# Building a graph's adjacency matrix in windows of 20 destinations and one PSUM bank a step, in place of 24 in two

**Profiler page.** One profiled execution on the slowest core, in us unless ns is written; L12 is line 12 of the kernel. 1 busy time (PEld: TensorE's weight loads), 2 busy tenths in 40 slices (PEclk: granted clock), 3 DMA queues, 4 the chain that ended last, 5 costly groups with the idle time before them and its releaser, 6 DMA issues.

```text
span 3286.7 us, 70211 instructions
## 1 busy us (share of the span) xinstructions
PE 2115.2 (64%) x19708; PEld 1418.3 (43%) x19709; DVE 1937.9 (59%) x6961; ACT 882.0 (27%) x1954; POOL 1538.4 (47%) x1618
## 2 busy tenths in 40 slices
PE   0788888887541111111111899997988888888887
PEld 0333333876541111111110899995444444444443
DVE  2787888644655545555455766666555555555555
ACT  0566666402310000000000000002444444444443
POOL 3000000002777777777776000002777777777775
PEclk9999999887655555555555999996999999999999
DMA  0000000002111111111111000001323322222222
GB/s 27 1 0 0 0 0 0 3 3 66 20 21 19 19 19 20 20 20 19 19 19 17 2 2 2 2 2 35 54 52 52 53 52 53 52 51 53 52 51 39
DMA packets 201882, 81.66 MB, mean 25 GB/s; under 512 B 147752, under 2 KB 201368, under 8 KB 201760
## 3 DMA queue, kind: packets, MB, share of 16 engines
q0 software_dynamic: 50176, 38.64, 7.4%
q1 hardware_dynamic: 151584, 41.21, 6.0%
HBM read 73.17 MB, written 6.53 MB: 24 GB/s over the span
## 4 chain that ended last, share of the span: by engine, by line
PE 37%; POOL 27%; issue 22%; DMA 5%; DVE 5%; ACT 2%; SPq 1%; POOLq 0%; DVEq 0%; ACTq 0%
POOL scr L484 16%; PE psum L588 12%; POOL adj L496 12%; PE psum L536 7%; PE psum L544 5%; DMA scr<-msg_table,scr 2%; PE psum L583 2%; DMA adj<-node_table,adj 2%; PE psum L712 1%; PE psum L706 1%; PE psum L722 1%; PE psum L728 1%; ACT adj L803 1%; PE psum L715 1%; SPq L363 1%
## 5 line engine op out<-in xcount | busy, mean ns | idle before, releaser
L484 POOL DMA_INDIRECT scr<-msg_table,scr x784 | 756.6, 965 | 946.7 <-issue 936.6
L496 POOL DMA_INDIRECT adj<-node_table,adj x784 | 749.5, 956 | 715.6 <-issue 691.4
L636 PE MATMUL psum<-scr 128*128 128x48 bf16 x2352 | 128.3, 214 | 790.5 <-DVEq L1133 790.5
L636 PEld LDWEIGHTS psum<-scr 128*128 128x128 bf16 x2352 | 102.8, 116 | 818.8 <-DVEq L1133 818.7
L588 PE MATMUL psum<-scr,adj 128*128 128x144 bf16 x6600 | 414.5, 226 | 0.0
L588 PEld LDWEIGHTS psum<-scr,adj 128*128 128x128 f16 x6600 | 412.9, 98 | 0.0
L795 ACT ACTIVATE adj<-psum 128x312 f32 (+1 forms) x784 | 320.2, 432 | 168.4 <-PE psum L544 163.5
L536 PE MATMUL psum<-scr 128*128 128x312 f16 (+1 forms) x1568 | 342.0, 301 | 11.8 <-DVE scr L1000 7.1
L998 DVE TENSOR_SCALAR scr<-iota_code,scr 128x600 f16<-128x600 f16 x784 | 259.4, 373 | 93.5 <-PE psum L536 85.4
L544 PE MATMUL psum<-adj,identh 128*128 x784 | 246.7, 315 | 66.0 <-issue 64.2
L829 ACT COPY scr<-idx_msg 128x4 uint32 (+1 forms) x196 | 37.6, 194 | 910.7 <-PE psum L636 908.7
(11 more groups left out here) (216 smaller groups left out, 3093.1 us busy)
## 6 DMA issues: line engine op xcount, KB each, us to landing
adj<-rel_rows SPq DMA_DIRECT2D x196, 128.0 KB
scr<-msg_table,scr POOLq DMA_INDIRECT x784, 2.4
adj<-node_table,adj POOLq DMA_INDIRECT x784
adj<-in_edge_attr_dram SPq DMA_DIRECT2D x390, 16.0 KB
msg_table<-scr SPq DMA_DIRECT2D x25, 192.0 KB, 1.8
node_table<-adj SPq DMA_DIRECT2D x1, 600.0 KB, 4.9
x<-in_x_dram SPq DMA_DIRECT2D x1, 576.0 KB
out_dram<-x SPq DMA_DIRECT2D x2, 288.0 KB
```

Of the source, the lines that this page charges most:

```text
L484: pool.indirect_dma_start(out=GM[:, k, t * D:(t + 1) * D], out_offset=None, in_=msg_table, in_offset=bass.IndirectOffsetOnAxis(ap=IDX[:, k ...
L496: pool.indirect_dma_start(out=G3[:, k, t, 0:D], out_offset=None, in_=node_table, in_offset=bass.IndirectOffsetOnAxis(ap=IDX3[:, k, t:t + 1 ...
L636: last = nc.tensor.matmul(psum[:, 4 + k % 2, 0:D], lhsT=OH1[:, k % 2, t, :], rhs=GP[:, k % 2, t, j, :], start=(t == 0 and j == 0), stop=(t ...
```

**Timings so far.**

| what | value |
|---|---|
| time, median of 3 runs | 3285.35 us (3279.17 to 3289.41) |
| the profiled execution, its span | 3286.7 us |
| busy over the span: TensorE, VectorE, ScalarE, GpSimd | 64%, 59%, 27%, 47% |
| write-backs (line 795) | 784, 320.2 us busy |
| VectorE from 100 to 600 us: the `OHQ` comparisons (line 998), the `OHR` ones (line 1000) | 256.7 us (776 of 784), 159.5 us (778 of 784) |
| from 400 to 600 us: busy TensorE, VectorE, ScalarE | 173.28, 159.03, 140.09 us |
| granted TensorE clock from 200 to 400 us | 0.95 |

**Computes.**

```python
_o = jnp.argsort(dst, stable=True)          # dst = 3125 * uniform**2: 16 edges a node at the dense end
src, dst = src[_o], dst[_o]
x = x + _L0_gnn_ref(src, dst, relu(layernorm(x)))   # two propagations with the normalised adjacency
x = x + _L1_gnn_ref(relu(layernorm(x)), ...)        # relational messages, gathered by edge
x = x + _L2_gnn_ref(relu(layernorm(x)), ...)        # ten propagations (Jacobi polynomials)
x = x + _L3_gnn_ref(relu(layernorm(x)), ...)        # an MLP on every edge
```

**Patch.** A window holds 20 destinations. A step has 25 x 20 = 500 columns in one of four PSUM banks in turn, with two one-hot matmuls, one identity matmul and one write-back, and a register load of the bases that stands behind both one-hot matmuls. TensorE no longer waits by itself for a bank: the identity matmul's wait covers it. The semaphore counts follow.

```diff
-WIN = 24
+WIN = 20
 QS = WIN + 2
-QH = -(-NT // 2)
-HALF = [(0, QH), (QH, NT)]
@@ TensorE
-                        pe.wait_ge(s_land, e + (2 * k + 2))
-                        for h, (q0, q1) in enumerate(HALF):
-                            for t in range(2):
-                                last = nc.tensor.matmul(psum[:, 4 + 2 * (k % 2) + h, 0:(q1 - q0) * WIN], lhsT=OHR[:, (2 * k + t) % RING, :],
-                                                        rhs=OHQ[:, (2 * k + t) % RING, q0 * WIN:q1 * WIN], start=(t == 0), stop=False)
-                            if h:
-                                last.then_inc(s_used, 1)
-                            elif k % BATCH == 0:
-                                pe.load(pe_base, base_row[0:1, bass.ds(i * UNR + k, BATCH)])
-                            b = pe.snap(pe_base[k % BATCH], min_val=0, max_val=LASTBASE)
-                            pe.wait_ge(s_land, e + (2 * k + 3 + h))
-                            nc.tensor.matmul(psum[:, 4 + 2 * (k % 2) + h, 0:(q1 - q0) * WIN], lhsT=identh2[:, :],
-                                             rhs=adj3[:, q0:q1, bass.ds(b, WIN)], start=False, stop=True).then_inc(s_built, 1)
+                        for t in range(2):
+                            last = nc.tensor.matmul(psum[:, 4 + k % 4, 0:NT * WIN], lhsT=OHR[:, (2 * k + t) % RING, :],
+                                                    rhs=OHQ[:, (2 * k + t) % RING, :], start=(t == 0), stop=False)
+                        last.then_inc(s_used, 1)
+                        if k % BATCH == 0:
+                            pe.load(pe_base, base_row[0:1, bass.ds(i * UNR + k, BATCH)])
+                        b = pe.snap(pe_base[k % BATCH], min_val=0, max_val=LASTBASE)
+                        pe.wait_ge(s_land, g + (k + 1))
+                        nc.tensor.matmul(psum[:, 4 + k % 4, 0:NT * WIN], lhsT=identh2[:, :],
+                                         rhs=adj3[:, :, bass.ds(b, WIN)], start=False, stop=True).then_inc(s_built, 1)
@@ ScalarE
-                        for h, (q0, q1) in enumerate(HALF):
-                            act.wait_ge(s_built, e + (2 * k + h + 1))
-                            nc.scalar.activation(adj3[:, q0:q1, bass.ds(b, WIN)],
-                                                 psum[:, 4 + 2 * (k % 2) + h, 0:(q1 - q0) * WIN].rearrange("p (q c) -> p q c", c=WIN),
-                                                 ACT.Copy, scale=0.5).then_inc(s_land, 1)
+                        act.wait_ge(s_built, g + (k + 1))
+                        nc.scalar.activation(adj3[:, :, bass.ds(b, WIN)], psum[:, 4 + k % 4, 0:NT * WIN].rearrange("p (q c) -> p q c", c=WIN),
+                                             ACT.Copy, scale=0.5).then_inc(s_land, 1)
```

More of the change, by code:

```diff
@@ L529, in _ @@
                     g = pe.snap(p * NH + i * UNR)
-                    e = pe.snap((p * NH + i * UNR) * 2)
                     for k in range(UNR):
                         pe.wait_ge(s_oh, g + k + 2)
-                        pe.wait_ge(s_land, e + (2 * k + 2))
-                        for h, (q0, q1) in enumerate(HALF):
-                            for t in range(2):
-                                last = nc.tensor.matmul(psum[:, 4 + 2 * (k % 2) + h, 0:(q1 - q0) * WIN], lhsT=OHR[:, (2 * k + t) % RING, :],
-                                                        rhs=OHQ[:, (2 * k + t) % RING, q0 * WIN:q1 * WIN], start=(t == 0), stop=False)
-                            if h:
-                                last.then_inc(s_used, 1)
-                            elif k % BATCH == 0:
-                                pe.load(pe_base, base_row[0:1, bass.ds(i * UNR + k, BATCH)])
-                            b = pe.snap(pe_base[k % BATCH], min_val=0, max_val=LASTBASE)
-                            pe.wait_ge(s_land, e + (2 * k + 3 + h))
-                            nc.tensor.matmul(psum[:, 4 + 2 * (k % 2) + h, 0:(q1 - q0) * WIN], lhsT=identh2[:, :],
-                                             rhs=adj3[:, q0:q1, bass.ds(b, WIN)], start=False, stop=True).then_inc(s_built, 1)
+                        for t in range(2):
[8 more added lines that the diff above has]
+                                         rhs=adj3[:, :, bass.ds(b, WIN)], start=False, stop=True).then_inc(s_built, 1)
             def transpose_pairs(turn, n, q, m0, c):
@@ L782, in _ @@
             most = act.value_load(passes[0:1, 0:1], min_val=0, max_val=N)
-            act.sem_inc(s_land, 4)
+            act.sem_inc(s_land, 1)
             act_base = [act.alloc_register(f"act_base{k}") for k in range(BATCH)]
@@ L786, in _ @@
                 with act.Fori(0, NH // UNR) as i:
-                    e = act.snap((p * NH + i * UNR) * 2)
-                    act.wait_ge(s_oh, act.snap(p * NH + i * UNR) + 2)
+                    g = act.snap(p * NH + i * UNR)
+                    act.wait_ge(s_oh, g + 2)
                     for k in range(UNR):
@@ L1001, in _ @@
                         last.then_inc(s_oh, 1)
-                dve.wait_ge(s_land, p * (2 * NH) + (2 * NH + 4))
+                dve.wait_ge(s_land, p * NH + (NH + 1))
                 vec.tensor_scalar(base_row[0:1, :], base_row[0:1, :], float(WIN), float(LASTBASE), ALU.add, ALU.min).then_inc(s_code, 1)
```

**Estimate beforehand.** The prediction took the build to be bound by a loop of dependences, not matmul columns or VectorE. Loop 86 us longer, about 11 us of stops hidden: 75 us slower and a little more, 3365 us, range 3325 to 3415 us.

**After the run.** Run time went up by 2.5%.

| kernel | time, us | build (first to last identity matmul), us |
|---|---|---|
| before | 3286.28 (4 runs) | 98.2 to 576.0: 477.8 |
| after | 3364.76 (3362.37 to 3369.82, 4 runs) | 98.1 to 657.1: 559.0 |

The ratio after to before is 1.0246, 95% interval 1.023 to 1.0261: slower by about 79 us. The profiled executions differ by 81.3 us (3368.0 less 3286.7) and the builds by 81.2 us, so all of it lies in the build.

A forecast was written before the change was run, and what follows sets the result against it.

The forecast's parts named there:

- All of the change lies in the build: Adjacency-matrix build, 392 steps in one pass, 478 us: the change acts only there, paced by a loop of dependences.
- The loop goes from 1.00 to 1.22 us: Ordinary build step: identity matmul, gap, write-back, gap grow to 0.37 + 0.12 + 0.60 + 0.13 = 1.22 us.
- 392 steps give 86 us more: Build: 392 loops of 1.22 us are 478 us, 86 more than before.
- The remaining 86 us are stops: Build before the change: 392 us are the loop, 86 us are stops, about 3.1 us at each of 28 register loads.
- The granted clock as a risk upward: TensorE: less work per microsecond could lower the granted clock (0.95 before) and make the kernel slower; no size given.
- The stops become shorter by 11 us in all: Build's register loads: stops fall where TensorE has some 0.4 us more slack, which hides about 11 us.
- A second pass: Build: a largest span of 20 or more destinations in a block adds a pass, over 500 us; held very unlikely.
- The other side: Build paced by number of instructions, VectorE next limit: about 0.95 us a step, shorter stops, 3250 us; faster given 8%.
- about 5 more for a larger matmul: Build's identity matmul: a little more than 75 us slower, should it grow by more than its small difference tells.

**Why the prediction was right.**

The main cause of the slowdown: the identity matmul of a step reads the window of the matrix that the write-back of the step before has just stored, so matmul and write-back form a loop that each step goes round once. Before, a step was two such loops of half the columns side by side, 1.00 us each. The second half's identity matmul started at 300.98 us, inside the first half's loop from 300.59 to 301.59, and its write-back stands behind the first half's (0.79 us for both, from 301.02):

```profile
300.98 0.29 PE L544 MATMUL psum<-adj,identh 128*128 x1
```

The change made it one loop of 1.24 us. With the two halves of the old kernel only made to wait for each other, nothing else, it slowed from about 3284 to 3421.69 us. With the new kernel's identity matmul freed of the wait and reading constant values at a register address (so that its sums are not kept), it took 3191.49 us in place of 3364.76.

Point by point:

- **All of the change lies in the build, which is bound by the dependence and not by columns or VectorE.** Right: the build grew by 81.2 us and the profiled span by 81.3. Busy time of TensorE's identity matmuls and ScalarE's write-backs fell, and the kernel slowed.
- **The loop goes from 1.00 to 1.22 us: matmul 0.37, gap 0.12, write-back 0.60, gap 0.13.** The mechanism held, and three of the four terms. Over the ordinary steps at the upper clock level the terms were, on average, 0.310 + 0.121 + 0.442 + 0.133 = 1.006 us before and 0.405 + 0.118 + 0.606 + 0.130 = 1.259 us after. The term that was mis-sized is the matmul: 0.06 us of growth was forecast, and it was 0.095. That forecast took its growth from the 7 ns between one-hot matmuls of 288 and 312 columns, which run close behind one another, and not from identity matmuls. Behind each other, two matmuls of 500 columns take 0.58 us and one 0.37, so a column costs about 0.42 ns at the 2.4 GHz level; 188 columns more than the 0.31 us of 312 columns make 0.39. The Trainium skill ("TensorE: Matmul & The Clock Gate", section "Single matmul latency") states (398 + N)/2.4 ns for one bf16 matmul at the warm clock, an estimate of 374 ns for 500 columns. The trace (f16) agrees with its shortest ones (382 ns), and the median is longer, 418.
- **392 steps give 86 us more.** Mis-sized: the 364 ordinary steps alone cost 94.6 us more (1.305 for 1.045 us on average), where 0.22 us each would be 80. The matmul makes 12 of the missing 14.5 us (what the other three terms were off by all but cancels), the clock 2.5. In 82 steps the write-back took 0.67 us and not 0.59; what ends these is not settled.
- **The remaining 86 us are stops, about 3.1 us at each of 28 loads.** This lumped two things. The 27 intervals with a stop took 3.59 us on average, 70 us more than ordinary steps of 1.00; the other 16 are the ordinary steps that were longer than 1.00, 14 of them in the 33 at the lower clock. The loads themselves take 3.35 and 1.34 us in turn.
- **The granted clock as a risk upward.** It fell from 0.95 to 0.89 in the build, and that cost little: 33 steps at the lower level cost 14.2 us before, 86 cost 16.7 after. In the longer loop the engine already waits for the write-back, so a step at the lower level is 0.19 us longer, where it was 0.43.
- **The stops become shorter by 11 us in all, as TensorE has more slack where they fall.** Measured 13.0 us: 27 intervals went from 96.9 to 83.9 us, 0.48 us each. The reason holds: the loads last as long as before, and start 0.47 us sooner behind the identity matmul. The forecast added the loop's 0.22 us to these intervals as well, and the measured ones did not grow by it; an interval is the time to the load, the load, and about 0.25 us behind it in both kernels, and the write-back is over meanwhile.
- **A second pass would come with a spread of 20 or more.** It did not: 392 write-backs are one pass. The spread of about 16 nodes in a block of 256 edges belongs to the end with 16 edges a node, which is the sparse end of this distribution.
- **The other side: the number of instructions sets the pace, VectorE's 1.07 us a step is the next limit, and fewer of them make it 3250 us.** Wrong as a limit of this kernel: TensorE had half the matmuls in the build (1,176 for 2,352) and the step took longer. A limit of 1.07 us could not hold either, as the step before took 1.00. The old kernel with its two banks, two identity matmuls and two write-backs kept, and only the window cut to 20, took 3261.31 us, 22 us less than before and 103 less than the one-bank kernel of the same columns.

The terms summed to 75 us, the forecast of 3365 us put about 5 more for a larger matmul, and about 79 came. The total is nearer than its terms are. Like for like, the ordinary steps were forecast at 80 us and cost 94.6; the stops were forecast at 5 us less (0.22 longer, 0.4 shorter each) and gave back 13. That these two errors nearly cancel is luck.

A version that keeps one bank and splits only the identity matmul and the write-back was not tried. TensorE would write one part of the bank while ScalarE reads the other. The Trainium skill ("PSUM — Partial Sum Buffer", section "PSUM bank collisions raise a hardware error") says that two engines on one bank and the same partitions at once raise an error even where the columns differ. No run here shows it. By that page the second bank is what let the halves run beside each other.

**What to carry to other kernels.**

Where an engine reads what another wrote one step before, add up the round trip of producer, gap, consumer, gap, and compare it with the step before counting instructions. Two half-size loops side by side, in two banks, cost their fixed parts twice in busy time and once in elapsed time; merging them saves work on engines that were waiting anyway and lengthens the only thing that counted. The narrower window was the good part of this change, and the merge the bad: test such parts by themselves.

**What the runs showed of the hardware that was not expected.**

- VectorE's pair of 500-element and pair of 128-element comparisons have a period of 0.85 us when nothing holds them back, though the mean durations add up to 1.19 us (2 x 344 + 2 x 249 ns) and the joined rows to 1.03 (0.61 + 0.42). Durations of neighbouring instructions on one engine overlap, and a limit taken as their sum is too high.
- The same load of 14 registers on TensorE takes 3.35 and 1.34 us in turn, within 0.03 us, in every kernel here that has it; ScalarE's take about 3.0 and 1.2. The longer one stands in the middle of the unrolled loop of 28 steps, the shorter at its start. Why they differ is open.
- The granted clock fell at or soon behind every longer load before and after, where TensorE idles about 3 us, and at 12 of the 14 in the kernel that had the loads and no wait for the write-back. At the shorter ones, where TensorE idles 1.1 to 1.3 us, it did not fall in the kernel before, and in the kernel after it fell at 11 of 13. From 100 to 420 us the granted clock was 0.95 before and 0.88 after; it was 0.94 in the kernel with the loads and without the wait, and 1.00 in the one that had neither.
- In the kernel without loads on TensorE, every 14th interval was still long, 1.0 to 2.5 us from the second on, three steps behind the place of the load: ScalarE's own loads stop the write-backs, and TensorE waits for a bank (24.5 us in 25 waits). Taking away TensorE's loads and the register address made the build 40 us shorter (338.8 for 378.9), less than the 56.8 us in 28 waits that stood at the loads. The kernel's time fell by 55 us (3136.8 for 3191.49), and the 15 us outside the build are not explained.
